# Products of constants in TensorE's waits of a four-layer cross-attention kernel

**Profile.** One profiled execution on the slowest core, in us unless ns is written; L12 is line 12 of the kernel. 1 busy time (PEld: TensorE's weight loads), 2 busy tenths in 40 slices (PEclk: granted clock), 3 DMA queues, 4 the chain that ended last, 5 costly groups with the idle time before them and its releaser, 6 DMA issues.

```text
span 2313.5 us, 40668 instructions
## 1 busy us (share of the span) xinstructions
PE 1852.8 (80%) x13184; PEld 1406.7 (61%) x13184; DVE 1335.2 (58%) x3255; ACT 1205.2 (52%) x2794; POOL 365.3 (16%) x835
## 2 busy tenths in 40 slices
PE   1889886787689988777768998777768899877777
PEld 1677665554477766555557776555546776665554
DVE  2667565763267756576226765666624675656742
ACT  1556443457355654355645555345655565543565
POOL 0000003421100001332200000233210000023321
PEclk7999998999799999898979999989888999998999
DMA  5000000000000000000000000000000000000000
GB/s 131 7 1 1 1 1 1 1 1 1 18 1 1 1 1 1 1 2 1 1 18 1 1 1 1 1 1 1 1 9 9 1 1 1 1 1 1 1 1 6
DMA packets 23858, 13.68 MB, mean 6 GB/s; under 512 B 9202, under 2 KB 23157, under 8 KB 23637
## 3 DMA queue, kind: packets, MB, share of 16 engines
q1 hardware_dynamic: 23636, 10.92, 1.9%
HBM read 9.86 MB, written 1.05 MB: 5 GB/s over the span
## 4 chain that ended last, share of the span: by engine, by line
PE 59%; DVE 22%; ACT 9%; issue 5%; DMA 2%; POOL 1%; SPq 1%; POOLq 0%; ACTq 0%; DVEq 0%
PE heads_out L922 9%; DVE nmax L1678 6%; PE turned L545 5%; PE chain_bank L605 4%; PE heads_out L861 3%; PE scores L475 3%; PE scores L477 3%; PE scores L476 3%; PE chain_bank L545 3%; PE turned L848 3%; PE heads_out L545 2%; PE scores L827 2%; PE chain_bank L475 2%; PE queries_m L475 2%; ACT L1064 2%
## 5 line engine op out<-in xcount | busy, mean ns | idle before, releaser
L1678 DVE TENSOR_REDUCE nmax<-scores 128x1 f32<-128x512 f32 (+1 forms) x768 | 517.3, 685 | 155.4 <-PE scores L477 76.0
L1204 ACT ACTIVATE probs<-scores,nmax 128x256 f32<-128x256 f32 (+1 forms) x512 | 292.9, 577 | 43.1 <-DVE nmax L1678 42.3
L1220 ACT ACTIVATE probs_t<-turned 128x512 f32<-128x512 f32 x384 | 219.9, 597 | 121.1 <-PE turned L848 114.9
L922 PE MATMUL heads_out<-probs_t,v 128*64 128x256 f32 (+1 forms) x2560 | 266.1, 402 | 3.2 <-ACT probs_t L1230 3.2
L1805 POOL TENSOR_TENSOR rstd<-var_eps,minus_half 128x2 f32<-128x2 f32 x80 | 58.1, 726 | 1261.1 <-DVE var_eps L1349 1213.5
L545 PE MATMUL turned<-ident,probs 128*128 128x128 f32 x1536 | 239.5, 279 | 5.1 <-ACT probs L1204 4.6
L545 PEld LDWEIGHTS turned<-ident,probs 128*128 128x128 f32 x1536 | 192.9, 145 | 46.2 <-ACT probs L1204 11.1
L1880 POOL CAST q_mask<-q_t 32x256 fp32r<-32x256 f32 x384 | 159.8, 416 | 287.6 <-DVE q_t L1402 89.4
L848 PE MATMUL turned<-shifted_mask,k_t 128*128 128x256 f32 x768 | 177.2, 321 | 26.7 <-ACT probs_t L1220 22.1
L827 PE MATMUL scores<-k_t,q_mask 128*128 128x256 f32 (+1 forms) x512 | 173.5, 396 | 24.8 <-DVE nmax L1678 12.2
L1005 ACT ACTIVATE t_hi<-queries_m 128x256 fp32r<-128x256 f32 (+1 forms) x256 | 98.0, 383 | 176.1 <-PE queries_m L477 175.1
(11 more groups left out here) (333 smaller groups left out, 3997.5 us busy)
## 6 DMA issues: line engine op xcount, KB each, us to landing
out_t<-ctx_dram SPq DMA_DIRECT2D x8, 192.0 KB, 2.7
v<-wqt_dram SPq DMA_DIRECT2D x2, 512.0 KB
wo<-wo_dram SPq DMA_DIRECT2D x2, 512.0 KB, 5.3
x<-x_dram SPq DMA_DIRECT2D x8, 128.0 KB, 2.6
y_dram<-x SPq DMA_DIRECT2D x8, 128.0 KB, 2.3
v<-wkt_dram SPq DMA_DIRECT2D x1, 512.0 KB
probs_t<-wv_dram SPq DMA_DIRECT2D x1, 512.0 KB
wff<-wff_dram SPq DMA_DIRECT2D x1, 512.0 KB, 6.7
```

What stands on the lines that cost most here:

```text
L922: last = nc.tensor.matmul(O[rows, 0:S], stationary, probs_t[:, h % ph.slots, kb, :], start=(kb == 0), stop=(kb == ph.kb - 1))
L1204: last = nc.scalar.activation(out, src, ACT.Exp, bias=nmax[:, h * QB + qb:h * QB + qb + 1], accum_out=sums[:, qb, h:h + 1])
L1220: nc.scalar.activation(half_probs[:, v % ph.halves, :, :], bank[:, :].rearrange("p (k q) -> p k q", k=2), ACT.Exp).then_inc(sem["attention ...
L1678: nc.vector.tensor_reduce(out, src, AX.X, ALU.max, negate=True).then_inc(sem["attention_max"], 1)
```

**Old kernel.**

- median of three runs: 2314.97 us (2311.60 to 2315.99)
- the profiled execution: 2315.39 us, its span 2313.5 us
- mean granted clock of TensorE: 0.920
- PE busy: 1852.8 us (80% of the span)
- DVE, ACT, POOL busy: 1335.2, 1205.2, 365.3 us
- chain that ended last: PE 59%, DVE 22%, ACT 9%, issue 5%
- one round: 570 us at the first, 567 us and 563 us at the next two

**Task.**

```python
# layer 0, 16 heads of 64
h = h + attention(norm(h), norm(h))           # self, wq1 wk1 wv1 wo1
h = h + attention(norm(h), ctx)               # cross, wq2 wk2 wv2 wo2
lin, gate = split(norm(h) @ w_ff1 + b_ff1); h = h + (lin * gelu(gate)) @ w_ff2 + b_ff2
# layer 1, one head
Q, V = layer_norm(h @ W_text + b_text), ctx @ W_audio + b_audio;  K = layer_norm(V)
h = layer_norm(softmax(Q K^T / sqrt(128)) V @ W_out + b_out + h)
# layer 2, 16 heads of 8: self, cross, MLP of 512
x = x + mha(ln1(x), ln1(x)); x = x + mha(ln2(x), ctx); x = x + gelu(ln3(x) @ w1 + b1) @ w2 + b2
# layer 3, 16 heads of 8: rms norm, rotated and normalised q and k, cross attention
y = x + attend(unit(rope(rms(x) @ wq)), unit(rope(ctx @ wk)), ctx @ wv) @ wout
```

**Modification.** A table `IDLE_PRODUCTS` names thirteen steps with a count of 2 to 11 each, 74 in a round. Where a step stands in it, TensorE first waits until the bank is free, then writes that many products of 128x128 by 128x512 of the two constant weights into the bank (each starts a new sum, so each overwrites the one before), and only then waits for the tile that the step needs; the step's own products overwrite the bank. The products raise no semaphore and nothing reads them. For the text, m1, m3, rms and ln1 transposes and for ln3 the place is ahead of the wait for `hat`; for "down" ahead of the wait for ACT's and DVE's hidden tile; for "up1" (bank X) between the m3 transposes and "up0", whose wait for `xz` follows; for "ctx" ahead of the wait for the transfer; for "qt1" at the step named "root", with nothing of the chain behind it for some units.

```diff
+IDLE_PRODUCTS = {
+    ("mid1", 0, "text_t"): 6, ("mid1", 0, "m1_t"): 3,
+    ("mid1", 1, "ln3"): 4, ("mid1", 1, "down"): 4, ("mid1", 1, "text_t"): 9, ("mid1", 1, "m1_t"): 11,
+    ("mid3", 0, "up1"): 5, ("mid3", 1, "m3_t"): 2, ("mid3", 1, "up1"): 4, ("mid3", 1, "rms_t"): 3,
+    ("mid3", 1, "qt1"): 10, ("start", 0, "ctx"): 9, ("start", 0, "ln1"): 4,
+}
...
+            def idle_products(key):
+
+                for _ in range(IDLE_PRODUCTS.get(key, 0)):
+                    nc.tensor.matmul(bank_of(key)[:, :], split["wtext"][0][:, :], split["wv1"][0][:, 0:512],
+                                     start=True, stop=True)
...
             def turn_tokens(key, src, blocks):
 
-                fill_bank(key)
+                if not IDLE_PRODUCTS.get(key):
+                    fill_bank(key)
...
             def turn_normalised(chain, s, norm_name, content, blocks=QB):
+                if IDLE_PRODUCTS.get((chain, s, content)):
+                    fill_bank((chain, s, content))
+                    idle_products((chain, s, content))
                 pe.wait_ge(sem["hat"], NORM[chain, s, norm_name])
                 turn_tokens((chain, s, content), xhat, blocks)
...
                     yield "ctx"
+                    fill_bank((name, s, "ctx"))
+                    if FILL[name, s, "ctx"] > 1:
+                        idle_products((name, s, "ctx"))
                     pe.wait_ge(sem[f"ctx_loaded{s}"], 16)
-                    fill_bank((name, s, "ctx"))
...
                     yield "down"
+                    if IDLE_PRODUCTS.get((name, s, "down")):
+                        fill_bank((name, s, "down"))
+                        idle_products((name, s, "down"))
                     pe.wait_ge(sem[bank_read((name, s, "l1"))], FILL[name, s, "l1"])
...
                     turn_normalised(name, s, "m3", "m3_t")
+                    fill_bank((name, s, "up1"))
+                    idle_products((name, s, "up1"))
                     for r in range(2):
...
                     queries(name, s, "wl3q")
+                    if IDLE_PRODUCTS.get((name, s, "qt1")):
+                        yield "root"
+                        fill_bank((name, s, "qt1"))
+                        idle_products((name, s, "qt1"))
                     yield from turn_queries(name, s)
```

**Effect.** Change in run time: -1.3%.

The changed kernel took 2287.18 us in the median of four runs (2279.84 to 2288.59), against 2315.48 us for the kernel before in the same comparison (2311.60 to 2318.47): a ratio of 0.987 [0.9851, 0.989]. The forecast of 2275 was 12 us too low; its range of 2247 to 2297 holds the result, and so, by a hair, does the likeliest case's own range of 2260 to 2288. The profiled execution of the changed kernel was the fastest of its four: 2279.84 us, with a span of 2278.0.

The account below looks back on a forecast made before the run. The prediction blamed TensorE's clock falling behind its waits (some 370 us low). Its terms gave 12.7 us a round, 50.8 in four, 53 with ctx, ln1 and round-one extras; a quarter given back left 40: 2275 us, range 2247 to 2297.

Parts of the forecast that it names:

- likeliest case: Whole kernel: the forecast of 2275 us, with a range of 2260 to 2288, given a chance of 0.52.
- text_t of stream 0: Text transposes, stream 0: 3.4 us of low clock behind the wait goes, PE busy throughout, 1.6 us a round gained.
- text_t of stream 1: Text transposes, stream 1: 6.9 us of low clock behind the wait goes, priced at 0.36, 2.5 us a round gained.
- l3 terms: Stream 1: m3_t, up1 and rms_t together gain 1.2 us a round, and qt1 another 1.2.
- m1_t of stream 1: m1 transposes, stream 1: 13.7 us low behind the wait, 4.9 at most; three fifths taken, 3.0 us a round.
- up1 of stream 0: Five products in the 2.06 us wait for `xz`: 3.4 us low behind it goes, 1.6 us a round gained.
- m1_t of stream 0: m1 transposes, stream 0: low clock behind the wait goes, 1.6 us a round and 1.7 more in round one.
- the clock was full behind ln3: ln3 and down: no low clock behind ln3 before the change, so no gain was counted there.
- ctx and ln1: ctx to ln1: a third of 10.3 us low goes, 1.2 us in three rounds; ln1's open products cost 2.8 us.
- All of it comes: Rival: m1_t and ctx's stretch gain in full, nothing is given back; 68 us, 2247 us, chance 0.19.
- Only the long waits matter: Rival: only waits of 3 us and more count (text_t and m1_t of stream 1, ctx); 23 us, 2292 us, chance 0.13.
- The falls move elsewhere: Rival: three quarters of the gain is given back as clock falls move to other places; 13 us, 2302 us, chance 0.08.

Follow-up runs that it names:

- tiny: The changed kernel with each added product cut from 512 columns to 32, same counts, places and waits: 2314.67 us, ratio 0.9993.
- more: The changed kernel plus products at four waits it leaves open (rinv, feed-forward product, split of m1, last shift of cross2): 2274.71 us, ratio 0.9817.
- no_m1t: The changed kernel without the eleven products of m1_t in stream 1: 2293.04 us, ratio 0.9879.
- no_qt1: The changed kernel without the ten products of qt1: 2291.18 us, ratio 0.9877.
- no_ln3: The changed kernel without the four products of ln3 in stream 1: 2286.90 us, ratio 0.9864.

**Why the prediction was right, and where its steps were off.**

**The mechanism** was right: PE's clock fell behind its own waits, and products of 512 columns in the wait keep it up. `tiny` shows that nothing else of the change does anything that can be measured. The mean clock came out at 0.948, inside the "0.94 to 0.95" that the prediction asked for.

**Terms that held.** text_t of stream 0 gave 1.6 us a round, as said, in all four rounds. text_t of stream 1 gave 2.1 for 2.5. The l3 terms (m3_t, up1 and rms_t, qt1) gave 11.9 for 9.6, and qt1's products were covered as the prediction said, though for a part only (1.5 of 2.3 us). That the l3 terms agree so well is in part luck: round one gave nothing (+0.1 us), round two 4.2, and in `more`, with the same products there, the four rounds together gave 1.5.

**Mis-sized terms.** m1_t of stream 1 was put at 3.0 us a round, out of a ceiling of 4.9, "so the clock may well fall in the middle". It gave 0.9: the clock fell in the middle four times, not once (950.4, 974.3, 1001.6 and 1049.4 us in round two). up1 of stream 0, 1.6 a round, gave nothing: that stretch now has low clock behind waits for `probs_t` and DVE's `out_t` with no products in them. m1_t of stream 0 gave 0.9 a round for 2.0: 3.3 in round one, as forecast, then 0.65, 0.63 and a loss of 0.87 in round four; half a microsecond of each is the lateness of ln3's transposes, which this stretch ends with.

**The step that failed** is "the clock was full behind ln3, the first of the earlier trace rows. Nothing." It cost 1.6 us a round. The clock that had been full there wasn't a property of the place: it was low there in three rounds of four with the four products and in all four without them. The prediction said as much of the untreated waits ("all come at other moments once the work ahead is quicker") and then didn't apply it to a treated one. The bank, which the prediction called free early in the long waits, comes free late at ln3, where the use before in bank Y is the keys2 product that DVE reads as `v`; that is the case it had bounded at "some tenths each", and it took 0.5. In text_t's long wait of stream 1 the products, too, start 0.6 us late (what releases them is DVE's instruction that writes the text norm's `xhat`). There the wait hides it in three rounds, with 0.4 us of it left; in round one the clock was low for 3.4 of the 3.75 us from the first product to the transposes, and nothing of the wait was left.

**ctx and ln1** were put at 0.8 us net and gave 8.9. But the price was off the other way: in ctx's stretch 27.1 us of low clock went and only 2.5 us of time with it, 0.09 for each, since PE there waits for POOL's masks at either clock (in round one 2.04 us before, 2.80 after). The rest came behind ln1, whose stretch reaches to the next round and isn't a price for its four products.

**The price of a low microsecond** was taken from the earlier trace rows as 0.48 and 0.36. Over the whole kernel 133 us less of low clock gave 36 us, 0.27 each. 0.44 holds for text_t in stream 0 (14.3 us low, 6.3 of time), 0.25 for stream 1's. Open products are in that, too: without the 9.2 us by which the stretch from rms_t to qt1's place grew it would be 0.34.

**What was given back**: the prediction let 13 of 53 us go; by the profiled executions 17 and 22 went, by the medians (28 us) 25. It is the same idea, sized too small. The net figure hides larger misses that cancel: by the ledger m1_t in both streams, ln3, up1 of stream 0 and text_t of stream 1 gave 28 us less than forecast, and ctx, ln1 and the l3 terms 10 more. That the median came to lie inside the likeliest case's range is luck to that extent.

**The rivals.** "All of it comes" is out. "Only the long waits matter" named 2292, and the kernel that treats only these took 2294. As a statement about the changed kernel it is wrong, but most of the gain is theirs; I had given it 0.13, and it deserved more. "The falls move elsewhere" is true as a mechanism (ln3, and the low stretches in self2 and cross2) and had the wrong size: not three quarters but a third to a half. Slower than before, by 0.2%, the kernel became only with twice the products.

**Left open.** What makes one wait of 1 to 2 us be followed by a fall and another, equal in length and in the work ahead, not. The rows of `more` show that there are such pairs, which points to the moment, but no run shows it alone, or how it would decide. It is open, too, whether it is their columns or the time they keep TensorE busy by which the products hold the clock up. The share of the short waits (5 alone, 7 on top) and the values of the single places (no_m1t 6 us, no_qt1 4) are differences of medians with overlapping intervals.

**What to carry to other kernels.**

Read the granted clock behind each wait of TensorE, not only the wait: a wait of 3 us that costs nothing itself can be followed by 7 us at half speed. Fill it with full-width products of constants in a bank that is already free, a few fewer than the wait holds, and check for each place who reads that bank last; products that outlast the wait cost time and bring nothing. Treat the long waits first, and expect a third to a half of what the stretches promise to come back elsewhere: behind the waits that stay short falls come and go with every change ahead of them. Price a low microsecond at 0.25 to 0.45, and near nothing where TensorE waits for another engine anyway.

**What the runs showed of the hardware.**

Products of 32 columns, as many and in the same places as those of 512, left the clock where it had been (0.923 against 0.920; 0.948 with the wide ones).

A wait of 1.72 us ahead of ln3's transposes had full clock behind it in the kernel before and half clock in no_ln3, with the same instructions on either side. In `more` the same place had full clock in round two (1.00) and a fall in round three (0.80), behind 31 us of the same work at full clock in both.

Executions of one kernel differ by 15 us, and the mean clock differs with them: tiny's fastest was 2309.33 us at 0.925, its slowest 2324.35 at 0.918. The Trainium skill (TensorE: Matmul & The Clock Gate, "What's actually happening") calls the cold stretch at a kernel's start run-variable; here the falls inside the kernel were so as well, in two profiled executions of the changed kernel (0.948 and 0.945).

More wide products than a wait holds brought no more clock: 0.948 with 74 a round, 0.950 with 148.
